# Fourth norms of four units on ScalarE, and new straight-line orders of all engines behind the experts

## The chip, the cores and the metric

One core of a Trainium2 chip. The metric is the device time of one execution in microseconds (us), the median of the runs. A profile is one execution of its own; its times are in us from the start of the span. PE is TensorE, DVE is VectorE, ACT is ScalarE, POOL is GpSimd, SP is SyncE.

## The reference, cut to what matters

The input is x, 2 x 1024 tokens of width 256, and a short context. Four blocks follow one another, each on the layer norm (mean and variance over the 256 columns) of the running x, each added back to x:

```
x = x + cross_attention(layernorm(x), ctx, mask)          # 16 heads, 77 keys
x = x + experts(layernorm(x))                             # 16 tokens a group compete for 64 expert slots
x = x + layernorm(x) @ W1.T + (sum of ctx over its 77 rows) @ W2.T / 77 + b   # "third"
y = layernorm(x)                                          # "fourth"
s = max(abs(y)) / 127                                     # ONE maximum over all 2048 tokens
x = x + (round(y / s) @ int8_weight.T) * s * weight_scale + bias
```

The maximum in the last block is global: no token can be rounded before all 2048 tokens have their fourth norm.

## The kernel before, in words

The 2048 tokens are 16 tiles of 128 tokens, paired into 8 **units** (`NU = 8`) of 256 tokens; x lives in SBUF for the whole kernel as `xres`, and `unit(k)` is [128, 2, 256] of it. Attention fills the first part of the span, the experts the second, to about 173.9 us. The change lies in what comes behind: spreading the experts' rows back to tokens, the third block, the fourth norm, the maximum, and the last product.

Every engine runs a list written out by hand, in order, and waits on semaphores. The steps behind the experts, by engine:

- TensorE, `turn(T, u)` (line 1740): 4 transposes of expert rows into one of four PSUM banks `tb`. `scatter(T)` (1751): 8 small matmul passes that put tile T's rows back to its tokens; it needs both `turn`s of T copied out. `third_turn(u)` (1762): 4 transposes of the third norm. `third(k)` (1772): the third block's product. `fourth_turn(u)` (1782): 4 transposes of the fourth norm. `keep_warm(n, ...)` (1525): n matmuls without a use. Then one product (1864) that turns the per-partition maxima around, and the last product (1878), 8 units, each after its rounded integers.
- ScalarE: `expert_rows` (804), `third_turned` (810), `fourth_turned` (815) copy the turned banks out to SBUF, so that they come free. In the end `a.activation(... Identity, bias=mround)` (871) makes the integers of each unit.
- VectorE: `add_experts(k)` (1221), `third_statistics` and `fourth_statistics` (881, 884: mean and variance), `third_norm` and `fourth_norm` (893: subtract the mean, multiply by rstd, two instructions of 128x256 a unit), `add_third(k)` (1239), `largest(k)` (1257: the maximum of |fourth norm|), then the global maximum, its scale, eight roundings in place in SBUF (1333), and eight output sums (1338).
- GpSimd: `root` (378, 380: rstd = (var + eps) ** -0.5 on 128x2), `add_constants(k)` (508) and `add_last_bias(k)` (517), each one instruction of 128x512 on SBUF alone.

`xn4` has two slots, used by units in turn: `fourth_norm(k)` may write its slot when `fourth_turn(k-2)` is done and `largest(k-2)` has read it. The same holds for `xn3`. `turn_order` fixes which of the four banks each turned block takes: block n may be turned when block n-4 has been copied out, and the copies are in ScalarE's list. The end of TensorE's list before the last product reads

```
fourth_turn(6)
pe.wait_ge(x3_ok, NU)
keep_warm(16, ident)
fourth_turn(7)
keep_warm(4, ident)
pe.wait_ge(am_ok, 1)
mm(pW[0][:, 0:P], am_row[:, :], ident, ...).then_inc(amax_p, 1)
keep_warm(10, ident)
```

where `x3_ok` counts `add_third` and `am_ok` says that VectorE has the per-partition maxima. VectorE's roundings wait for the scale, and for ScalarE's copies of all turned fourth norms.

Of the kernel before, what the change touches and what calls it, by code (L numbers as in the profile page):

```python
# [34 lines left out]
P = 128  # L35
# [22 lines left out]
BIG = 2.0 ** 100  # L58
ROUND = 1.5 * 2.0 ** 23
# [33 lines left out]
def build(nc, x, ctxT, maskT, WqT, WkT, WvT, bv, WoT, bo, ctrl, f1, f2, fbias, WT, Wb, w8T,  # L93
# [4 lines left out]
    with ExitStack() as ctx:  # L98
# [60 lines left out]
        def early(words):  # L159
# [38 lines left out]
        rstd = sb("rstd", [P, 4, TB])  # L198
        mx = sb("mx", [P, 2, H])
# [44 lines left out]
            ("rows", 0, 0), ("rows", 0, 1), ("rows", 1, 0), ("rows", 1, 1), ("rows", 2, 0), ("rows", 2, 1),  # L244
            ("rows", 3, 0), ("rows", 3, 1), ("rows", 4, 0), ("rows", 4, 1), ("rows", 5, 0), ("rows", 5, 1),
            ("third", 0), ("rows", 6, 0), ("rows", 6, 1), ("rows", 7, 0), ("rows", 7, 1), ("rows", 8, 0),
            ("rows", 8, 1), ("rows", 9, 0), ("rows", 9, 1), ("third", 1), ("third", 2), ("rows", 10, 1),
            ("rows", 10, 0), ("rows", 11, 1), ("rows", 11, 0), ("rows", 12, 1), ("rows", 12, 0),
            ("rows", 13, 1), ("rows", 13, 0), ("fourth", 0), ("third", 3), ("third", 4), ("rows", 14, 0),
            ("rows", 14, 1), ("rows", 15, 0), ("rows", 15, 1), ("third", 5), ("fourth", 1), ("third", 6),  # L250
            ("fourth", 2), ("third", 7), ("fourth", 3), ("fourth", 4), ("fourth", 5), ("fourth", 6),
# [4 lines left out]
        def integers(k):  # L256

            return [xh, xl][k % 4 // 2][:, k % 2 * 2 * D:(k % 2 + 1) * 2 * D]

# [51 lines left out]
        p1_p, x3_ok, cadd_ok = (sem(n) for n in ("p1_p", "x3_ok", "cadd_ok"))  # L311
        am_ok, amax_p, scale_ok, badd_ok, rnd_ok, xq_ok = (
# [53 lines left out]
        def _(pool):  # L366
# [143 lines left out]
            def fourth_root(k):  # L510
                root(2 + k % 2, 2, st4, k + 1, rs4_ok)

            def add_last_bias(k):

                pool.wait_ge(s8_in, 32)
                pool.wait_ge(xn4_ok, k + 1)
                g.tensor_tensor(unit(k), unit(k), b8_s.unsqueeze(1).to_broadcast([P, 2, D]), ALU.add).then_inc(badd_ok, 1)
# [3 lines left out]
            third_root(1)  # L521
            third_root(2)
            add_constants(1)
# [29 lines left out]
        def _(act):  # L553
# [257 lines left out]

            def fourth_turned(u):
# [7 lines left out]
            expert_rows(1, 1)  # L820
            expert_rows(2, 0)
            expert_rows(2, 1)
# [10 lines left out]
            expert_rows(7, 1)  # L833
            expert_rows(8, 0)
            expert_rows(8, 1)
            expert_rows(9, 0)
            expert_rows(9, 1)
            third_turned(1)
            third_turned(2)
            expert_rows(10, 1)  # L840
            expert_rows(10, 0)
            expert_rows(11, 1)
            expert_rows(11, 0)
            expert_rows(12, 1)
            expert_rows(12, 0)
            expert_rows(13, 1)
            expert_rows(13, 0)
            fourth_turned(0)
            third_turned(3)
            third_turned(4)  # L850
            expert_rows(14, 0)
            expert_rows(14, 1)
            expert_rows(15, 0)
            expert_rows(15, 1)
# [3 lines left out]
            third_turned(7)  # L858
            fourth_turned(2)
            fourth_turned(3)  # L860
# [13 lines left out]
        def _(dve):  # L874
# [367 lines left out]
            def fourth_statistics(k):  # L1242
                dve.wait_ge(x3_ok, k + 1)
                after(dve, xn4_ok, k - 1)
                statistics(2 * k, 2, 2 + k % 2, st4)

            def fourth_norm(k):
# [4 lines left out]
                own.settle()  # L1252
                normed(2 * k, 2, 2 + k % 2, lambda t: xn4[:, k % 2, t * D:(t + 1) * D], xn4_ok)

            def largest(k):
                dve.wait_ge(xn4_ok, k + 1)
                own.did(v.tensor_reduce(am[:, k:k + 1], xn4[:, k % 2, :], X, ALU.max, apply_absolute_value=True))
# [6 lines left out]
            add_experts(2)  # L1264
            third_statistics(2)
            third_norm(1)
# [5 lines left out]
            third_statistics(3)  # L1272
            largest(0)
            add_experts(4)
            third_statistics(4)
            add_third(1)
            fourth_statistics(1)
            third_norm(3)
            add_third(2)
            fourth_norm(1)  # L1280
            fourth_statistics(2)
            largest(1)
            third_norm(4)
            add_experts(5)
# [31 lines left out]
            own.settle()  # L1316
# [25 lines left out]
        def _(pe):  # L1342
# [433 lines left out]
            def fourth_turn(u):  # L1776
                k, m = turns["fourth", u]
                pe.wait_ge(xn4_ok, u + 1)
# [11 lines left out]
            scatter(0)  # L1790
            turn(2, 0)
            turn(2, 1)
# [5 lines left out]
            turn(4, 1)  # L1798
            scatter(3)
            turn(5, 0)  # L1800
            turn(5, 1)
            scatter(4)
            third_turn(0)
            turn(6, 0)
# [3 lines left out]
            turn(7, 0)  # L1808
            turn(7, 1)
            scatter(6)  # L1810
            turn(8, 0)
            scatter(7)
            turn(8, 1)
            turn(9, 0)
            turn(9, 1)
            third_turn(1)
# [110 lines left out]
```

## Time and profile before

| | |
|---|---|
| median of 3 runs | 241.66 us (241.24 to 242.75) |
| the profiled execution's own time | 243.28 us |
| its span | 241.2 us |
| mean granted TensorE clock | 0.986 of 2.4 GHz |
| PE busy / DVE busy / ACT busy / POOL busy | 225.3 / 192.0 / 135.2 / 97.3 us |

The span is what the profiler saw between the first and the last instruction; the execution's own time has some 2 us more around it. Busy shares are averages over stages with different limits; the change is behind 173.9 us, and only that stretch is read closely. In a timeline, instructions of one kind back to back are merged: "1.38 ... x4" is the time of four together.

### The profile page before, as it was taken

To read this page: it belongs to the slowest core of one execution; us is meant where nothing else is said; L and a number is where in the kernel's file an instruction comes from. 1 tells how busy PE (TensorE), PEld (TensorE's weight loads), DVE (VectorE), ACT (ScalarE), POOL (GpSimd) and SP (SyncE) were. 2 spreads that over 40 slices of the span, in tenths; PEclk is the share of its full clock that TensorE was granted. 3 is DMA by queue.
4 is the path that set the end of the run, shared out by engine and by line. 5 is a ranking of instruction groups with operands and counts; after the bars stand their busy time and mean duration, and the time that the engine had idled before them with its cause. 6 is when DMAs were issued, how large, how long until landed. Compare 5 with 4: busy or idle time off the path is not lost.

```text
span 241.2 us, 5761 instructions
## 1 busy us (share of the span) xinstructions
PE 225.3 (93%) x2148; PEld 178.1 (74%) x2148; DVE 192.0 (80%) x393; ACT 135.2 (56%) x245; POOL 97.3 (40%) x131
## 2 busy tenths in 40 slices
PE   8499999999999999999999979999899999995984
PEld 6368887878687677867776549999867687784784
DVE  3489999999999898999899601368627889899694
ACT  2425557475556758586654873268875736423280
POOL 1142622210515516364375850002024849989300
PEclk9889999999999999999999999999999999999799
DMA  6990000000000000000009994010000000000037
GB/s 189 267 319 16 1 3 0 0 4 0 3 0 3 4 0 1 3 0 3 1 23 329 427 422 196 3 46 3 3 0 3 1 1 3 0 0 3 0 104 245
DMA packets 10207, 15.86 MB, mean 66 GB/s; under 512 B 1809, under 2 KB 8645, under 8 KB 9669
## 3 DMA queue, kind: packets, MB, share of 16 engines
q1 hardware_dynamic: 9277, 14.70, 17.7%
q10 hardware_dynamic: 904, 0.80, 1.1%
q8 instruction: 17, 0.28, 0.5%
q14 instruction: 9, 0.07, 0.1%
HBM read 13.40 MB, written 2.10 MB: 64 GB/s over the span
## 4 chain that ended last, share of the span: by engine, by line
PE 82%; DVE 7%; DMA 3%; ACT 2%; issue 2%; POOL 2%; ACTq 1%; DVEq 0%; POOLq 0%
PE pW L1422 6%; PE pS L1397 6%; PE pS L1740 6%; PE pS L1709 6%; PE pS L1386 5%; PE pS L1727 5%; PE pS L1364 4%; PE pS L1382 4%; PE pS L1751 3%; PE pS L1436 3%; PE pS L1878 3%; DMA sel<-in_repeatI 3%; PE pW L1772 3%; PE pW L1364 3%; PE pW L1478 2%; PE pS L1478 2%
## 5 line engine op out<-in xcount | busy, mean ns | idle before, releaser
L560 ACT COPY arena<-pS 128x512 f32<-128x512 f32 (+2 forms) x59 | 29.9, 525 | 19.0 <-PE pS L1397 11.1
L881 DVE BATCH_NORM_STATS2 st<-xres 128x6 f32<-128x256 f32 x64 | 23.8, 414 | 6.9 <-DMA xres<-in_x 6.5
L893 DVE TENSOR_SCALAR arena<-xres,mv,rstd 128x256 f32<-128x256 f32 x64 | 25.7, 444 | 2.2 <-POOL rstd L380 1.4
L804 ACT COPY arena<-pS 128x512 f32<-128x512 f32 x32 | 17.3, 591 | 13.5 <-PE pS L1740 13.0
L586 ACT ACTIVATE arena<-arena 128x1232 f32<-128x1232 f32 x16 | 19.8, 1235 | 8.6 <-DVE arena L940 8.6
L380 POOL TENSOR_TENSOR rstd<-var,mhalf 128x2 f32<-128x2 f32 x32 | 23.2, 727 | 2.7
L929 DVE TENSOR_REDUCE mx<-pS 128x16 f32<-128x1232 f32 x16 | 22.9, 1430 | 0.9 <-PE pS L1386 0.8
L378 POOL TENSOR_SCALAR var<-mv 128x2 f32<-128x2 f32 x32 | 7.8, 245 | 38.7 <-DVE mv L884 38.7
L940 DVE TENSOR_TENSOR arena<-pS,mx 128x1232 f32<-128x1232 f32 x16 | 23.0, 1438 | 0.2
L948 DVE TENSOR_REDUCE sm<-arena 128x16 f32<-128x1232 f32 x16 | 22.4, 1408 | 0.0
L424 POOL TENSOR_TENSOR bd<-arena,cst 128x512 fp32r<-128x512 f32 x16 | 16.6, 1050 | 13.3 <-ACT arena L560 12.4
L411 POOL COPY arena<-rinv 128x512 f32<-128x512 f32 x8 | 4.9, 612 | 35.9 <-DVE rinv L954 35.9
L1212 DVE TENSOR_SCALAR arena<-pS,fb_s 128x128 f32<-128x128 f32 x16 | 4.5, 344 | 18.3 <-PE pS L1709 18.3
L1397 PE MATMUL pS<-cst,arena 128*128 128x128 f32 x117 | 18.5, 277 | 0.1
L1740 PE MATMUL pS<-cst,sel 128*128 128x128 f32 x128 | 17.3, 277 | 0.9 <-DVE sel L1217 0.9
L1740 PEld LDWEIGHTS pS<-cst,sel 128*128 128x128 f32 x128 | 14.2, 141 | 5.3 <-issue 3.7
L1397 PEld LDWEIGHTS pS<-cst,arena 128*128 128x128 f32 x117 | 13.6, 141 | 3.9 <-issue 3.0
L560 ACT COPY arena<-pW 128x512 f32<-128x512 f32 (+2 forms) x21 | 10.9, 521 | 9.4 <-PE pW L1397 5.2
L1772 PE MATMUL pW<-w_s,arena 128*128 128x256 f32 x64 | 15.4, 384 | 0.2 <-ACT arena L810 0.2
L1422 PE MATMUL pW<-arena 128*32 128x256 f32 x256 | 15.5, 382 | 0.0
L1709 PE MATMUL pS<-sel,arena 128*64 128x128 f32 x256 | 14.2, 273 | 1.0 <-ACT sel L560 1.0
L1709 PEld LDWEIGHTS pS<-sel,arena 128*64 128x64 f32 x256 | 14.0, 137 | 1.4 <-issue 1.4
(131 smaller groups left out, 514.3 us busy)
## 6 DMA issues: line engine op xcount, KB each, us to landing
arena<-in_f SPq DMA_DIRECT2D x8, 512.0 KB, 7.6
arena<-in_f SPq DMA_DIRECT2D x4, 1024.0 KB, 14.9
out<-xres SPq DMA_DIRECT2D x8, 256.0 KB, 2.2
xres<-in_x SPq DMA_DIRECT2D x7, 256.0 KB, 7.7
xres<-in_x SPq DMA_DIRECT2D x2, 128.0 KB, 2.8
sel<-in_WkT ACTq DMA_DIRECT2D x1, 256.0 KB, 3.7
arena<-in_WqT ACTq DMA_DIRECT2D x1, 256.0 KB, 6.8
sel<-in_WvT SPq DMA_DIRECT2D x1, 256.0 KB
```

The costliest lines, as they stand in the source:

```text
L380: g.tensor_tensor(rstd[:, n, 0:tiles], var[:, n, 0:tiles], mhalf[:, 0:tiles], ALU.pow).then_inc(done, 1)
L560: a.copy(dst, src(wb[k])).then_inc(work_out[k], 1)
L881: own.did(v.bn_stats(st6[:, n, t, :], xres[:, T + t, :]))
L893: ins = v.tensor_scalar(dst(t), xres[:, T + t, :], mv[:, n, t, 0:1], rstd[:, n, t:t + 1], ALU.subtract, ALU.mult)
L929: own.did(v.tensor_reduce(by_head(mx[:, T % 2, :]), heads(pS4[:, :, 0:BK]), X, ALU.max))
L940: v.tensor_tensor(probability(T), heads(pS4[:, :, 0:BK]), by_head(mx[:, T % 2, :]).unsqueeze(3).to_broadcast([P, JR, HB, NK]), ALU.subtrac ...
L948: own.did(v.tensor_reduce(by_head(sm[:, T % 2, :]), probability(T), X, ALU.add))
L1397: ins = tp(wb[k][:, i * P:(i + 1) * P], prob[:, T % 2, c * P:(c + 1) * P], ident)
L1422: ins = mm(pAV[32 * j:32 * j + 32, o * Q:(o + 1) * Q], vb[:, u // UB, (2 * j + o) * 2 + n, :], probT[:, u % 2, chunk_at(j, o, n), :], star ...
L1709: ins = mm(banks[u % 4][h * F:(h + 1) * F, i * P:(i + 1) * P], f1_s[:, c, e, :], selT[:, c, e, :], start=(c == 0), stop=(c == C - 1))
L1740: ins = tp(tb[k][:, n * D + c * P:n * D + (c + 1) * P], interT[:, c, g0:g0 + 2, :].rearrange("p g e -> p (g e)"), ident)
L1772: ins = mm(pW[k % 2][:, t * D:(t + 1) * D], xn3T[:, k % 2, c, t * P:(t + 1) * P], w1_s[:, c, :], start=(c == 0), stop=(c == C - 1))
```

## The change

1. `ACT_FOURTH = (4, 5, 6, 7)`: for these units VectorE no longer applies the fourth norm. GpSimd computes, behind rstd, mean * rstd and then its negative (`shift4`), two more instructions on 128x2 with a wait before each. ScalarE applies rstd * x + shift in two activations of 128x256 a unit (`fourth_norm` in its list). It signals `xn4a_ok`, and `fourth_ready` picks the right semaphore for whoever reads.
2. `largest` counts on a semaphore of its own, `largest_ok`; whoever writes an `xn4` slot waits for it.
3. The lists of all four engines and `turn_order` are in a new order behind the experts. Among it: `largest(4)` moves behind `fourth_statistics(7)`; `add_last_bias(1)` to `(7)` move on GpSimd behind all roots; TensorE runs `third(4)` behind the last scatter, `fourth_turn(2)` behind `third_turn(7)`.

```diff
+ACT_FOURTH = (4, 5, 6, 7)
...
+        def fourth_ready(eng, k):
+
+            if k in ACT_FOURTH:
+                eng.wait_ge(xn4a_ok, ACT_FOURTH.index(k) + 1)
+            elif k >= 0:
+                eng.wait_ge(xn4_ok, len([u for u in range(k + 1) if u not in ACT_FOURTH]))
...
             def fourth_root(k):
-                root(2 + k % 2, 2, st4, k + 1, rs4_ok)
+                if k not in ACT_FOURTH:
+                    root(2 + k % 2, 2, st4, k + 1, rs4_ok)
+                else:
+                    n = 2 + k % 2
+                    root(n, 2, st4, k + 1, pool_s)
+                    own.n += 1
+                    own.settle()
+                    own.did(g.tensor_tensor(shift4[:, k % 2, 0, :], mv[:, n, 0:2, 0], rstd[:, n, 0:2], ALU.mult))
+                    own.settle()
+                    g.tensor_scalar(shift4[:, k % 2, 1, :], shift4[:, k % 2, 0, :], -1.0, None, ALU.mult).then_inc(rs4_ok, 1)
...
             third_root(0)
             add_constants(0)
             third_root(1)
+            add_constants(1)
             third_root(2)
-            add_constants(1)
             fourth_root(0)
             add_last_bias(0)
             add_constants(2)
             third_root(3)
             fourth_root(1)
             third_root(4)
-            add_last_bias(1)
+            add_constants(3)
             fourth_root(2)
-            add_constants(3)
             third_root(5)
             add_constants(4)
-            add_last_bias(2)
             third_root(6)
             add_constants(5)
             fourth_root(3)
             add_constants(6)
+            third_root(7)
             fourth_root(4)
+            add_constants(7)
+            fourth_root(5)
+            fourth_root(6)
+            fourth_root(7)
+            add_last_bias(1)
+            add_last_bias(2)
             add_last_bias(3)
-            third_root(7)
-            fourth_root(5)
             add_last_bias(4)
-            add_constants(7)
-            fourth_root(6)
             add_last_bias(5)
-            fourth_root(7)
             add_last_bias(6)
             add_last_bias(7)
...
+            def fourth_norm(k):
+                n = 2 + k % 2
+                act.wait_ge(rs4_ok, k + 1)
+                if k >= 2:
+                    b, m = turns["fourth", k - 2]
+                    act.wait_ge(turn_p[b], m)
+                    act.wait_ge(largest_ok, k - 1)
+                for t in range(2):
+                    ins = a.activation(xn4[:, k % 2, t * D:(t + 1) * D], xres[:, 2 * k + t, :], ACT.Identity,
+                                       bias=shift4[:, k % 2, 1, t:t + 1], scale=rstd[:, n, t:t + 1])
+                ins.then_inc(xn4a_ok, 1)
...
             third_turned(6)
             third_turned(7)
+            fourth_norm(4)
+            fourth_norm(5)
             fourth_turned(2)
+            fourth_norm(6)
+            fourth_norm(7)
             fourth_turned(3)
             fourth_turned(4)
             fourth_turned(5)
...
             def fourth_statistics(k):
                 dve.wait_ge(x3_ok, k + 1)
-                after(dve, xn4_ok, k - 1)
+                fourth_ready(dve, k - 2)
                 statistics(2 * k, 2, 2 + k % 2, st4)
...
             add_third(3)
             third_norm(5)
             fourth_statistics(3)
+            add_experts(7)
+            third_norm(6)
+            third_statistics(7)
             add_third(4)
-            third_norm(6)
             fourth_statistics(4)
-            add_experts(7)
+            third_norm(7)
             fourth_norm(3)
-            third_statistics(7)
             add_third(5)
             fourth_statistics(5)
-            third_norm(7)
-            fourth_norm(4)
             largest(3)
             add_third(6)
-            largest(4)
             fourth_statistics(6)
-            fourth_norm(5)
             add_third(7)
             fourth_statistics(7)
-            fourth_norm(6)
+            largest(4)
             largest(5)
-            fourth_norm(7)
             largest(6)
             largest(7)
...
+            turn(15, 1)
+            scatter(14)
+            turn(15, 0)
+            third_turn(4)
+            fourth_turn(1)
+            scatter(15)
+            third_turn(5)
             third(4)
-            turn(15, 0)
-            turn(15, 1)
-            third_turn(5)
-            scatter(14)
-            scatter(15)
-            fourth_turn(1)
+            third_turn(6)
             third(5)
-            third_turn(6)
-            fourth_turn(2)
             third(6)
             third_turn(7)
+            fourth_turn(2)
             fourth_turn(3)
+            third(7)
             fourth_turn(4)
-            third(7)
             fourth_turn(5)
             fourth_turn(6)
             pe.wait_ge(x3_ok, NU)
```

## Rows read from the trace of the kernel before

**Rows 1.** Windows, one late stretch: busy us by engine, granted clock (PEclk), DMA share, GB/s.
```profile
220.00:226.00 6.00, 4.11 (x21) 3.11 (x22) 5.65 (x15) 1.17 (x2) 4.98 (x6) 0.72 0.01 3
```

**Rows 2.** Chain of waits, TensorE's stretch behind the experts: start us, us, what.
```profile
175.87 0.58 PE pS L1751 x8
...
182.83 0.59 PE pS L1762 x4
183.42 0.44 PE pS L1740 x4
...
185.01 1.73 PE pW L1772 x8
```

**Rows 3.** Chain of waits, the end of the span.
```profile
206.59 0.70 DVE xres L1239
...
223.67 2.88 PE pW L1525 x16
...
227.42 0.24 PE pW L1864 x2
...
229.96 7.92 PE pS L1878 x64
```

**Rows 4.** Timeline of VectorE: start us, us, line, operation, tiles, count.
```profile
209.44 0.73 DVE L893 TENSOR_SCALAR arena<-xres,mv,rstd 128x256 f32<-128x256 f32 x2
210.09 0.74 DVE L881 BATCH_NORM_STATS2 st<-xres 128x6 f32<-128x256 f32 x2
...
211.08 0.69 DVE L1221 TENSOR_TENSOR xres<-xres,pS 128x512 f32<-128x512 f32 x1
...
219.94 0.68 DVE L1239 TENSOR_TENSOR xres<-xres,pW 128x512 f32<-128x512 f32 x1
...
228.49 1.69 DVE L1333 TENSOR_SCALAR arena<-arena,am 128x512 f32<-128x512 f32 x4
```

**Rows 5.** Timeline of TensorE: the last third product and the last turn ahead of the warm-up.
```profile
217.50 1.96 PE L1772 MATMUL pW<-w_s,arena 128*128 128x256 f32 x8
...
222.55 1.11 PE L1782 MATMUL pS<-cst,arena 128*128 128x128 f32 x4 [1.81 <-DVE arena L893]
```

**Rows 6.** Groups by line and form, ScalarE, whole span: busy us, mean ns, idle before.
```profile
L579 ACT ACTIVATE arena<-pS,cst 128x256 f32<-128x256 f32 x8 | 3.4, 474 | 2.9 <-PE pS L1364 2.9
...
L871 ACT ACTIVATE xh<-arena,mround 128x512 fp32r<-128x512 f32 x4 | 2.7, 716 | 1.5 <-DVE arena L1333 1.5
```

**Rows 7.** The same view from 184 us on, GpSimd's small operations.
```profile
L380 POOL TENSOR_TENSOR rstd<-var,mhalf 128x2 f32<-128x2 f32 x15 | 11.0, 734 | 1.3
...
L378 POOL TENSOR_SCALAR var<-mv 128x2 f32<-128x2 f32 x14 | 3.6, 259 | 5.6 <-DVE mv L884 5.6
```

**Rows 8.** Timeline of ScalarE, copies back to back.
```profile
217.31 1.57 ACT L815 COPY arena<-pS 128x512 f32<-128x512 f32 x3
```

**Rows 9.** Windows of half a microsecond: TensorE's clock falls and comes back.
```profile
222.00:222.50 0.50, 0.00 (x0) 0.00 (x0) 0.50 (x3) 0.00 (x0) 0.42 (x1) 0.94 0.00 0
...
225.50:226.00 0.50, 0.50 (x5) 0.36 (x4) 0.43 (x3) 0.00 (x0) 0.41 (x1) 0.64 0.00 0
```

**Rows 10.** Timeline of VectorE, two norms of the attention stage.
```profile
125.86 2.54 DVE L893 TENSOR_SCALAR arena<-xres,mv,rstd 128x256 f32<-128x256 f32 x2
```

**Rows 11.** Timeline of GpSimd, the same stretch.
```profile
125.85 1.04 POOL L424 TENSOR_TENSOR bd<-arena,cst 128x512 fp32r<-128x512 f32 x1
126.98 1.27 POOL L402 TENSOR_TENSOR xl<-arena,xh 128x512 fp32r<-128x512 f32 x1
```

**Rows 12.** Timeline of GpSimd, the last biases.
```profile
222.75 1.27 POOL L517 TENSOR_TENSOR xres<-xres,arena 128x512 f32<-128x512 f32 x1
224.64 1.27 POOL L517 TENSOR_TENSOR xres<-xres,arena 128x512 f32<-128x512 f32 x1 [0.62 <-DVE arena L893]
```

**Rows 13.** Timeline of VectorE, the last norm and the last two reductions.
```profile
223.23 1.26 DVE L893 TENSOR_SCALAR arena<-xres,mv,rstd 128x256 f32<-128x256 f32 x2
224.41 1.27 DVE L1257 TENSOR_REDUCE am<-arena 128x1 f32<-128x512 f32 x2
```

More of the change, by code:

```diff
@@ L243, in build @@
         turn_order = (
-            ("rows", 0, 0), ("rows", 0, 1), ("rows", 1, 0), ("rows", 1, 1), ("rows", 2, 0), ("rows", 2, 1),
+            ("rows", 0, 0), ("rows", 0, 1), ("rows", 1, 0), ("rows", 1, 1), ("rows", 2, 1), ("rows", 2, 0),
             ("rows", 3, 0), ("rows", 3, 1), ("rows", 4, 0), ("rows", 4, 1), ("rows", 5, 0), ("rows", 5, 1),
[L246 to L251, printed above, removed]
+            ("rows", 6, 0), ("third", 0), ("rows", 7, 0), ("rows", 6, 1), ("rows", 7, 1), ("third", 1),
+            ("rows", 8, 1), ("rows", 9, 1), ("rows", 8, 0), ("rows", 9, 0), ("third", 2), ("rows", 10, 0),
+            ("rows", 10, 1), ("rows", 11, 0), ("rows", 11, 1), ("rows", 12, 0), ("rows", 12, 1),
+            ("rows", 13, 1), ("third", 3), ("rows", 13, 0), ("fourth", 0), ("rows", 14, 1), ("rows", 14, 0),
+            ("rows", 15, 1), ("rows", 15, 0), ("third", 4), ("fourth", 1), ("third", 5), ("third", 6),
+            ("third", 7), ("fourth", 2), ("fourth", 3), ("fourth", 4), ("fourth", 5), ("fourth", 6),
             ("fourth", 7))
@@ L833, in _ @@
             expert_rows(7, 1)
+            third_turned(1)
+            expert_rows(8, 1)
             expert_rows(8, 0)
-            expert_rows(8, 1)
+            expert_rows(9, 1)
             expert_rows(9, 0)
-            expert_rows(9, 1)
-            third_turned(1)
             third_turned(2)
@@ L841, in _ @@
             expert_rows(10, 0)
+            expert_rows(11, 0)
             expert_rows(11, 1)
-            expert_rows(11, 0)
+            expert_rows(12, 0)
             expert_rows(12, 1)
-            expert_rows(12, 0)
             expert_rows(13, 1)
+            third_turned(3)
             expert_rows(13, 0)
             fourth_turned(0)
-            third_turned(3)
+            expert_rows(14, 1)
+            expert_rows(14, 0)
+            expert_rows(15, 1)
+            expert_rows(15, 0)
             third_turned(4)
[L851 to L854, printed above, removed]
             third_turned(5)
@@ L1251, in fourth_norm @@
                     dve.wait_ge(turn_p[b], m)
-                own.settle()
+                after(dve, largest_ok, k - 1)
                 normed(2 * k, 2, 2 + k % 2, lambda t: xn4[:, k % 2, t * D:(t + 1) * D], xn4_ok)
             def largest(k):
-                dve.wait_ge(xn4_ok, k + 1)
-                own.did(v.tensor_reduce(am[:, k:k + 1], xn4[:, k % 2, :], X, ALU.max, apply_absolute_value=True))
+                fourth_ready(dve, k)
+                v.tensor_reduce(am[:, k:k + 1], xn4[:, k % 2, :], X, ALU.max, apply_absolute_value=True).then_inc(largest_ok, 1)
             add_experts(0)
@@ L1264, in _ @@
             add_experts(2)
+            third_norm(1)
             third_statistics(2)
-            third_norm(1)
             add_third(0)
@@ L1272, in _ @@
             third_statistics(3)
+            add_third(1)
             largest(0)
+            fourth_statistics(1)
             add_experts(4)
+            third_norm(3)
             third_statistics(4)
-            add_third(1)
-            fourth_statistics(1)
-            third_norm(3)
+            fourth_norm(1)
             add_third(2)
-            fourth_norm(1)
+            largest(1)
             fourth_statistics(2)
-            largest(1)
+            add_experts(5)
             third_norm(4)
-            add_experts(5)
             third_statistics(5)
@@ L1790, in _ @@
             scatter(0)
+            turn(2, 1)
             turn(2, 0)
-            turn(2, 1)
             scatter(1)
@@ L1798, in _ @@
             turn(4, 1)
+            turn(5, 0)
             scatter(3)
-            turn(5, 0)
             turn(5, 1)
+            turn(6, 0)
             scatter(4)
             third_turn(0)
-            turn(6, 0)
+            turn(7, 0)
             scatter(5)
```

38 lines of the change are left out of this document (19 added, 19 removed).

## The prediction, made before the changed kernel ran

> **What bounds the kernel now.** I read the page's shares first, then the stretch behind the experts by windows, then the chain of waits, then each engine's timeline. The reader should see in the chain where the limit changes hands: behind the experts it is TensorE without a gap until 206.5 us, and from the `add_third` at 206.59 VectorE [rows 3], with one step on TensorE at 222.55 [rows 5]. From 220 to 226 us TensorE is busy only 4.11 of 6 us and its mean granted clock is 0.72 [rows 1]. Then the chain is TensorE's again, but for a poor reason: 16 warm-up matmuls take 2.88 us from 223.67, the last `fourth_turn` stands behind them, and the product that turns the maxima starts at 227.42 [rows 3]. VectorE had the maxima ready about 226.1: its last two reductions end at 224.41 + 1.27 = 225.68 [rows 13], and two small ones follow. After 227.42 the tail is fixed: scale, first rounding at 228.49 [rows 4], first integers, 7.92 us of last product from 229.96 [rows 3].
>
> So the change is worth what it moves in three things: when `add_third(7)` is done (call it E, before 219.94 + 0.68 = 220.6 [rows 4]), when the warm-up starts, and what runs beside the roundings.
>
> **TensorE up to the last third product.** Prices from the chain: scatter 0.57, a turn 0.44, a turn behind a scatter 0.59, a third product 1.73 [rows 2]. At 175.87 four turns are done in either order. Up to the end of `third(7)` the new list has 40 turns (28 of rows, 8 third, 4 fourth), 16 scatters, each with a turn behind it, and 8 third products: 40 x 0.44 + 16 x 0.57 + 16 x 0.15 + 8 x 1.73 = 43.0, so 218.83 if nothing is waited for. I followed each of its waits with the prices below; the tightest, `scatter(15)` and `third(7)` behind ScalarE's copies, still have 0.26 us. Before, `third(7)` ended at 217.50 + 1.96 = 219.46 [rows 5], so the new order gains at most 0.6 us here. Backwards from 218.83 (three third products, and four turns), `third(4)` ends at 211.88.
>
> **VectorE from there.** Prices, from start to start: a norm 0.65, statistics with their aggregates 0.99 [rows 4], a sum that its own statistics wait for 0.72 (219.94 plus 0.68 and a small gap), a `largest` 0.60 (1.27 for two that overlap) [rows 13]. From 212.01, 0.13 behind `third(4)`, the new list has `add_third(4)`, statistics, `third_norm(7)`, `fourth_norm(3)`, `add_third(5)`, statistics, `largest(3)`, `add_third(6)`, statistics: 3 x 0.72 + 3 x 0.99 + 2 x 0.65 + 0.60 = 7.03, so `add_third(7)` starts at 219.05, just behind `third(7)`, and E = 219.8. That is 0.9 us earlier: two norms (1.3 us) and one `largest` (0.6) left this stretch, and later starts take half of it back.
>
> **The norms on ScalarE.** GpSimd's root costs 0.22 to 0.26 plus 0.73 [rows 7]; the two additions are small operations at 0.3 each with their waits, 0.6 a unit. Roots 4 to 6 are hidden: root 6 ends at 220.7. No row shows this activation from SBUF with both a scale and an offset. The nearest are the 128x256 one from PSUM with an offset, 0.474, and the 128x512 one from SBUF, 0.716 [rows 6]. Two of 256 columns cost 0.7 at least and 1.3 at most; I take 0.9, nearer the first row, which has the shape. A copy between others costs 0.49 (three in 1.57) [rows 8]. `fourth_norm(6)` may not overwrite its slot before `largest(4)`, which now stands behind `fourth_statistics(7)`: 219.8 + 1.0 + 0.6 = 221.4. That wait ends last: ScalarE's norm 6 is done at 222.3, and `fourth_turn(6)` starts at 222.35 where it started at 222.55. So of the 0.9 us only 0.2 is left: **the norm left VectorE, but the chain still passes through VectorE's queue to give the slot back**. Behind waiting `fourth_norm(6)` and `(7)` on ScalarE queue the copies of turned units 3 to 7; norm 7 ends near 223.4, four copies at 0.49 by 225.4, in time.
>
> VectorE itself is then done earlier: `largest(7)` by 224.1 and the maxima by 224.5, against 226.1. This 1.6 us is not cashed. TensorE idles from 219.7 to 222.35, longer than the 1.81 us of before [rows 5], at whose end its clock was on the way to the low level (0.94 in the half microsecond to 222.50) and came back only about 225.9 [rows 9]. I expect the same: `fourth_turn(6)` plus 16 warm-up matmuls take 4.0 us as before (222.55 to 226.55), and the turning product starts at 227.2 instead of 227.42.
>
> **The last biases beside the roundings.** This is the new cost. Before, GpSimd's seven late `add_last_bias` are spread out and the last ends at 225.91 [rows 12]. Now seven stand behind root 7, which ends about 222.4; at 1.25 each (1.27 overlapping) the last ends near 231.2. VectorE's roundings start at 228.3. What such a pair does to each other the trace shows: two norms issued beside GpSimd's 128x512 instructions take 2.54 us instead of 0.73 [rows 10], and end just after GpSimd's end, at 127.04 and 128.40; GpSimd's second began 0.09 after its first ended, with VectorE's second still waiting [rows 11]. Norm 7 of before paid the same: 1.26 instead of 0.73, while a bias ran from 222.75 to 224.02; the two `largest` beside the next bias took their usual time [rows 12, 13]. A rounding is the same instruction on SBUF alone, 128x512, and runs at 0.40 each (1.69 for four) [rows 4], where a `largest` of as many columns takes 0.60: it and the norm are of one kind, the `largest` of another. So I expect each rounding to wait for one bias, in turn, 1.33 us apart: with biases ending at 228.65, 229.95 and 231.35, roundings 0, 1 and 2 end at 228.85, 230.15 and 231.55. Integers 2 take 0.05 + 0.73 more, the product of unit 2 starts at 232.45 and six units at 0.99 (7.92 / 8) end at 238.4. Before they ended at 229.96 + 7.92 = 237.88. **Net +0.5 us.** The eight output sums, 0.75 each, start behind the roundings, near 233.6; product 4 needs the first of them at 234.4, just in time.
>
> The Trainium skill, SBUF — State Buffer, section "Who interferes with whom", states this more strictly: a `tensor_scalar` of VectorE in its two-port mode and a GpSimd instruction exclude each other for the whole instruction, whichever issued first, and a `tensor_reduce` never takes part. The rows agree on who waits; they show GpSimd losing only about 0.13 us a turn. By the page's rule GpSimd would lose a whole rounding each time, the biases would end 0.5 us later and the forecast would be 0.5 us higher, in the range anyway.
>
> **The rivals.**
> - The roundings don't wait (working in place, it is not held as a norm is, or GpSimd gives way). For: no row shows a rounding beside GpSimd. Against: the held norms [rows 10, 13]. Then only the 0.2 us of the turning product stays: 241.4.
> - TensorE's clock stays at the high level through the wait. The 16 warm-ups then take 1.8 us, the turning product starts at 225.4, roundings from 226.5; four roundings wait for biases, the fourth ends at 231.6, product 3 starts at 232.5 and the end is 237.45: 0.4 us less than before, 241.2. With no wait in the roundings as well it would be 2 us, 239.7. Against it: the idle stretch is longer than the one that lost the clock.
> - The new order packs TensorE and VectorE better than my walk (each of 100 prices is uncertain by hundredths), E comes 1 us earlier still and `largest(4)` with it: 240.4 or less.
> - Slower: TensorE starves in the last product. It stands idle 1.2 us before unit 0 and 0.35 before units 1 and 2, where before it had no gap between units. If the clock falls in there, a unit costs 1.93 instead of 0.99; three such units are +2.8 on top of +0.5: 245. It decides from the point where the granted clock in 229 to 233 us is below 1. Against it: before, the clock held across a gap of about 1.2 us ahead of the product at 229.96 [rows 3].
> - The change not doing what it says: if ScalarE were late with norm 4, `fourth_statistics(6)` would wait for it; it has 0.2 us to spare (norm 4 ends near 217.8), so this costs tenths.
>
> **How the numbers follow.** The profiled execution took 243.28 with a span of 241.2; the forecast for one like it is 243.8. Against the median of 241.66 it is 242.1. Chances: forecast 0.52, no wait in the roundings 0.15, clock kept 0.10 (a fifth of it the 2 us case), better packing 0.11, slower by starving or by a stall that I missed 0.12. Within 1%, 2.4 us, is about what a measurement of this kernel can tell from no change. Most of the first three and half of the packing case are within it: faster 0.09, same 0.80, slower 0.11. The range, 240.3 to 243.7, takes in the rounding rival, the page's stricter lock, the activation's upper price (+0.4) and part of the packing; 0.1 is left out on each side.
>
> **What the changed profile should show.** `add_third(7)` starting at 219 to 219.3; ScalarE's norm 6 waiting for a `TENSOR_REDUCE` of VectorE; a low clock from about 222.5; the turning product near 227.2; roundings at line 1333's successor with a mean well above 0.48, each ending just behind a bias of GpSimd; gaps of TensorE between the first three units of the last product. Wrong if the roundings keep 0.48, if the clock holds, or if TensorE waits between 176 and 218 us.

## The result, and the profile after

The changed kernel takes 243.19 us (median of 19, 242.22 to 245.59), the kernel before 241.09 us beside it (median of 19): ratio 1.0105, 95% interval 1.0083 to 1.0127. It is slower by 1%, 2.1 us between the medians, where +0.45 us was forecast; the time lies in the range of 240.3 to 243.7.

The two profiled spans are alike, 241.2 and 241.1 us, and mislead: in this profile the changed kernel comes to its first turn behind the experts 1.81 us earlier (172.13 against 173.94), by nothing that the change touches; a second profile of the kernel before has it at 171.79. So both are read from that first turn on; "stretch" below is the time from it to the end of the span. In the table, times are us behind the first turn; "forecast" is the prediction's time less 173.94. Two rows need a word. The forecast had the maxima ready at 224.5, the end of the copy of their row, which takes 0.23 alone; the table gives its start. The turning product is given by the timeline, which has it 0.16 ahead of the chain of waits in both kernels, so the forecast's 227.2 is set back by as much.

| behind the first turn | before | forecast | after |
|---|---|---|---|
| `add_third(7)` starts | 46.00 | 45.1 | 45.04 |
| `fourth_turn(6)` starts | 48.61 | 48.4 | 48.83 |
| copy of the row of maxima starts | 51.97 | 50.3 | 50.71 |
| turning product starts | 53.3 | 53.1 | 53.6 |
| first rounding starts | 54.55 | 54.4 | 54.85 |
| eight roundings take | 3.27 | about 5.3 | 5.17 |
| last product ends | 63.9 | 64.5 | 65.4 |
| span ends | 67.26 | 67.8 | 68.97 |

The stretch is 1.7 us longer than in the first profile of before (67.26) and 1.56 longer than in the second (67.41).

The changed kernel's chain of waits, start and length in us, answers to [rows 3]:

```profile
207.79 0.70 DVE xres L1256
...
216.81 1.10 ACT arena L839 x2
...
219.04 0.67 DVE am L1292
...
219.81 1.10 ACT arena L839 x2
...
220.96 0.66 PE pS L1813 x4
221.62 2.92 PE pW L1556 x16
...
225.90 0.24 PE pW L1895 x2
...
228.28 1.50 DVE arena L1364
...
229.81 0.73 ACT xh L906
...
230.58 6.99 PE pS L1909 x56
```

The reader should see the step at 219.04: a `largest` of VectorE (L1292), and behind it the two norms on ScalarE (L839) and only then `fourth_turn(6)` at 220.96. That is `largest(4)` giving the slot back. Then come the 16 warm-ups, 2.92 us from 221.62 on. VectorE has its row of maxima from 223.27 on, and the turning product starts 2.5 us later. TensorE's own timeline, which answers to [rows 5], gives the wait with what ended it:

```profile
217.96 0.66 PE L1813 MATMUL pS<-cst,arena 128*128 128x128 f32 x4 [0.56 <-ACT arena L839]
220.96 0.66 PE L1813 MATMUL pS<-cst,arena 128*128 128x128 f32 x4 [2.34 <-ACT arena L839]
221.45 3.08 PE L1556 MATMUL pW<-cst 128*128 128x256 bf16 x16
```

It idled 2.34 us ahead of `fourth_turn(6)`, where it was 1.81 before. Its clock, in windows with the granted clock third from the right, answers to [rows 9]: high until 222.0, at the low level (0.5 of 2.4 GHz) for most of the warm-ups, and on its way back in 225 to 226.

```profile
221.50:222.00 0.50, 0.50 (x8) 0.45 (x6) 0.20 (x2) 0.50 (x2) 0.50 (x2) 1.00 0.00 0
222.00:222.50 0.50, 0.50 (x5) 0.37 (x3) 0.50 (x1) 0.50 (x2) 0.50 (x1) 0.51 0.00 0
...
225.00:226.00 1.00, 1.00 (x9) 0.84 (x8) 0.00 (x0) 0.58 (x1) 1.00 (x2) 0.79 0.00 0
```

What is new is at the roundings. First VectorE's timeline with all eight merged, then single ones (the first two, and one of the six behind them), then GpSimd's last two biases:

```profile
217.17 0.69 DVE L1274 TENSOR_TENSOR xres<-xres,pW 128x512 f32<-128x512 f32 x1
218.00 0.75 DVE L916 BATCH_NORM_STATS2 st<-xres 128x6 f32<-128x256 f32 x2
...
222.84 0.43 DVE L1350 COPY am_row<-am 128x128 f32<-128x128 f32 x1
...
226.98 5.17 DVE L1364 TENSOR_SCALAR arena<-arena,am 128x512 f32<-128x512 f32 x8
```

```profile
226.98 1.38 DVE L1364 TENSOR_SCALAR arena<-arena,am 128x512 f32<-128x512 f32 x1
228.28 1.49 DVE L1364 TENSOR_SCALAR arena<-arena,am 128x512 f32<-128x512 f32 x1
...
230.09 0.48 DVE L1364 TENSOR_SCALAR arena<-arena,am 128x512 f32<-128x512 f32 x1
```

```profile
226.82 1.26 POOL L536 TENSOR_TENSOR xres<-xres,arena 128x512 f32<-128x512 f32 x1
228.03 1.45 POOL L536 TENSOR_TENSOR xres<-xres,arena 128x512 f32<-128x512 f32 x1
```

Rounding 0 began while a bias ran from 226.82 to 228.08 and ended at 228.36; rounding 1 waited for the next bias, to 229.48, and ended at 229.77; the others take 0.48 each; four back to back overlap to 1.69 in [rows 4]. The last bias took 1.45 instead of 1.27.

ScalarE's and GpSimd's new operations, groups from 205 to 232 us (busy us, mean ns, idle before):

```profile
L839 ACT ACTIVATE arena<-xres,shift,rstd 128x256 f32<-128x256 f32 x8 | 4.3, 591 | 2.3 <-DVE am L1292 1.4 <-POOL shift L530 0.9
...
L530 POOL TENSOR_SCALAR shift<-shift 128x2 f32<-128x2 f32 x4 | 0.9, 233 | 0.3
...
L528 POOL TENSOR_TENSOR shift<-mv,rstd 128x2 f32<-128x2 f32 x4 | 0.8, 194 | 0.3
```

### The profile page after: what moved, and what is told of

It reads as the page before. It is cut to its first block, busy times and chain, and to the rows that moved or that the text cites. A ratio compares the mean times of both kernels' runs of the same rounds, so it can differ in the third digit from the quotient of the medians.

```text
span 241.1 us, 5763 instructions
## 1 busy us (share of the span) xinstructions
PE 225.5 (94%) x2148; PEld 177.7 (74%) x2148; DVE 190.6 (79%) x385; ACT 139.0 (58%) x253; POOL 99.0 (41%) x139
## 4 chain that ended last, share of the span: by engine, by line
PE 82%; DVE 5%; POOL 3%; DMA 3%; ACT 2%; issue 2%; SPq 2%; DVEq 0%; POOLq 0%; ACTq 0%
PE pS L1771 7%; PE pW L1453 6%; PE pS L1428 6%; PE pS L1740 6%; PE pS L1417 5%; PE pS L1758 5%; PE pS L1782 4%; PE pS L1413 4%; PE pS L1467 3%; DMA xres<-in_x 3%; PE pS L1909 3%; PE pW L1395 3%; PE pW L1803 3%; PE pW L1509 2%; PE pS L1509 2%; PE pW L1428 2%
## 5 line engine op out<-in xcount | busy, mean ns | idle before, releaser
L928 DVE TENSOR_SCALAR arena<-xres,mv,rstd 128x256 f32<-128x256 f32 x56 | 22.2, 440 | 1.8 <-POOL rstd L390 1.4
L1771 PE MATMUL pS<-cst,sel 128*128 128x128 f32 x128 | 18.1, 279 | 0.9 <-DVE sel L1252 0.9
```

The costliest lines, as they stand in the source:

```text
L928: ins = v.tensor_scalar(dst(t), xres[:, T + t, :], mv[:, n, t, 0:1], rstd[:, n, t:t + 1], ALU.subtract, ALU.mult)
L1771: ins = tp(tb[k][:, n * D + c * P:n * D + (c + 1) * P], interT[:, c, g0:g0 + 2, :].rearrange("p g e -> p (g e)"), ident)
```

## The experiments

All were timed beside the kernel before on their own chip, so medians of different experiments are best compared by their ratios. "Stretch" is from the first turn to the end of the profiled span; the two columns behind it say when, in us behind the first turn, the last rounding and TensorE's last product end; the last column is what the eight roundings take.

| kernel | median us | ratio to before, interval | stretch | last rounding ends | last product ends | roundings |
|---|---|---|---|---|---|---|
| changed | 243.19 | 1.0105 (1.0083 to 1.0127) | 68.97 | 60.02 | 65.43 | 5.17 |
| biases_after_rounding | 241.19 | 1.0029 (0.9999 to 1.0059) | 67.46 | 57.94 | 64.05 | 3.26 |
| warm_early | 242.69 | 1.0058 (1.0032 to 1.0084) | 68.64 | 59.64 | 64.51 | 7.10 |
| both_mended | 238.94 | 0.9885 (0.9849 to 0.9922) | 65.28 | 55.81 | 61.93 | 3.26 |
| both_mended_2 | 239.29 | 0.993 (0.9903 to 0.9957) | 65.24 | 55.78 | 61.89 | 3.26 |
| warm_six | 242.93 | 1.0116 (1.0091 to 1.0141) | 68.79 | 59.83 | 64.70 | 6.07 |
| before_late_biases | 244.93 | 1.0195 (1.0159 to 1.0232) | 69.17 | 60.37 | 65.79 | 5.03 |
| before_warm_early | 240.68 | 0.9971 (0.9945 to 0.9997) | 66.34 | 56.86 | 62.97 | 3.26 |
| norms_back | 244.95 | 1.0146 (1.0106 to 1.0187) | 70.49 | 60.97 | 67.09 | 4.02 |
| norms_back_mended | 241.57 | 0.9999 (0.9974 to 1.0024) | 66.84 | 57.38 | 63.50 | 3.26 |
| norm7_back | 239.97 | 0.9963 (0.9937 to 0.9989) | 66.19 | 56.35 | 62.46 | 3.26 |
| before_again | one run | | 67.41 | 57.91 | 64.01 | 3.27 |
| before, first profile | | | 67.26 | 57.82 | 63.93 | 3.27 |

**Biases out of the roundings' way** (biases_after_rounding).

```diff
             add_last_bias(5)
+            pool.wait_ge(rnd_ok, NU)
             add_last_bias(6)
             add_last_bias(7)
```

> The changed kernel, but GpSimd waits for all eight roundings before its last two of the late biases, so that only the first five (done before the roundings start) can stand beside anything of VectorE that matters. Theory A (a rounding is held while a 128x512 bias of GpSimd runs): the eight roundings take about 3.3 us instead of 5.17, the first integers come 1 us earlier, TensorE has no gap between units 0 and 1 of the last product, and the kernel is 1.0 to 1.4 us faster than the changed one, so about 1 us over the kernel before. Rival B (the roundings are slow for another reason, or it doesn't matter for the end): same time as the changed one, within 0.3 us.

VectorE's roundings, and GpSimd's biases in two groups, the second behind them:

```profile
226.22 3.26 DVE L1365 TENSOR_SCALAR arena<-arena,am 128x512 f32<-128x512 f32 x8
```

```profile
220.09 6.17 POOL L536 TENSOR_TENSOR xres<-xres,arena 128x512 f32<-128x512 f32 x5
229.55 2.55 POOL L536 TENSOR_TENSOR xres<-xres,arena 128x512 f32<-128x512 f32 x2 [3.29 <-DVE arena L1365]
```

One added wait takes 1.5 us off the stretch, and what the median lies above that of the kernel before falls from 2.1 us to 0.7. Theory A holds: the held roundings are nearly the whole loss.

**The biases' move alone, in the kernel before** (before_late_biases): biases 1 to 5 leave their places among the roots and stand behind root 7; biases 6 and 7 stood there already.

```diff
-            add_last_bias(1)
...
             fourth_root(7)
+            add_last_bias(1)
+            add_last_bias(2)
+            add_last_bias(3)
+            add_last_bias(4)
+            add_last_bias(5)
             add_last_bias(6)
             add_last_bias(7)
```

> The kernel before with one part of the change alone: last biases 1 to 7 stand on GpSimd behind all roots. Theory A: seven biases run from about 223 to 231.6 (in the time of the first profile), two or three of the eight roundings end just behind one of them, the roundings take over 5 us instead of 3.3, and the kernel is 1.0 to 1.5 us slower than before. Rival B: roundings are not held, the time is that of before within 0.3 us. Rival C: the earlier roots bring VectorE forward and win back what the roundings lose: faster than before.

```profile
220.75 8.88 POOL L517 TENSOR_TENSOR xres<-xres,arena 128x512 f32<-128x512 f32 x7
```

```profile
221.23 2.21 DVE L893 TENSOR_SCALAR arena<-xres,mv,rstd 128x256 f32<-128x256 f32 x2
223.36 1.26 DVE L1257 TENSOR_REDUCE am<-arena 128x1 f32<-128x512 f32 x2
...
224.86 1.02 DVE L1319 COPY am_row<-am 128x128 f32<-128x128 f32 x1
...
227.27 5.03 DVE L1333 TENSOR_SCALAR arena<-arena,am 128x512 f32<-128x512 f32 x8
```

It costs 1.8 us in the stretch, and 1.95% in the timed runs, 4.4 us between the medians: more than the 1.0 to 1.5 us of the theory. The direction is clear, the size in the timed runs is not explained. Part of it is seen here: beside the seven biases not only the roundings are held (5.03) but norm 7, whose two instructions are the only ones of L893 that take 2.21 together, and the copy of the row of maxima (1.02 instead of 0.23). The two `largest` behind it take their usual 1.26. Its median lies 1.9 us above its own profiled run; what those other executions did more isn't shown.

**Fewer warm-ups** (warm_six).

```diff
-            keep_warm(16, ident)
+            keep_warm(6, ident)
```

> The changed kernel with 6 warm-up matmuls instead of 16 ahead of the last fourth turn; 10 matmuls without a use are left out. Theory A (TensorE's own list, not VectorE or ScalarE, sets when the maxima are turned, so VectorE's earlier maxima are not cashed): the turning product starts 1.5 to 1.9 us earlier, four roundings instead of two are held by the biases, and the end comes 0.5 to 1.9 us earlier. Rival B: the turning product has to wait for something else that is as late; same time. Rival C: with fewer matmuls TensorE's clock is still at the low level in the last product, where a unit costs up to 1.93 us instead of 0.99: slower than the changed kernel by 1 us or more.

The turning product starts 1.1 us earlier (52.5), not 1.5 to 1.9: the clock was low sooner, and `fourth_turn(6)` took 0.99 us instead of 0.66. Four roundings are held instead of two, and the last of the eight ends nearly where it did (59.83 against 60.02). Stretch 68.79 against 68.97, less than the 0.5 us that theory A asked at least; ratio to before 1.0116 against 1.0105.

TensorE's last product does end 0.7 us earlier, at 64.70, and the kernel doesn't follow. The reason stands behind it. The eight output sums stand behind all roundings in VectorE's list, and each starts a transfer of 256 KB to memory. Here are the windows with the busy share of the DMA engines second from the right, of the kernel before and of the changed one:

```profile
237.00:238.00 1.00, 0.87 (x8) 0.67 (x6) 0.79 (x2) 0.00 (x0) 0.00 (x0) 1.00 0.85 279
```

```profile
237.00:238.00 1.00, 0.56 (x5) 0.36 (x3) 0.80 (x2) 0.00 (x0) 0.00 (x0) 1.00 1.04 343
```

and the time from a transfer's issue to its landing, before, changed and warm_six:

```profile
DMA to landing us min/median/max: 2.1/2.2/2.3
```

```profile
DMA to landing us min/median/max: 2.2/2.7/3.2
```

```profile
DMA to landing us min/median/max: 2.2/3.0/3.2
```

Before, each sum waits for its product, one a 0.96 us, and the transfers have gaps. Where the roundings end late, the products are ready, the sums run back to back 0.68 us apart, and the transfers queue: at 343 GB/s one takes about 0.76 us (an estimate, 256 KB by that rate). In changed, warm_six and warm_early the span ends 8.95, 8.96 and 9.00 us behind the last rounding, though the last product ends at 65.4, 64.7 and 64.5 (in before_late_biases, with roundings held too, it is 8.80). So the late biases pin the roundings' end, the roundings' end pins the transfers, and a faster front is not cashed. No experiment moved the transfers by themselves.

**Warm-ups into the wait** (warm_early), and **both** (both_mended, and again as both_mended_2).

```diff
-            fourth_turn(6)
             pe.wait_ge(x3_ok, NU)
-            keep_warm(16, ident)
+            keep_warm(14, ident)
+            fourth_turn(6)
+            keep_warm(2, ident)
             fourth_turn(7)
```

both_mended has in GpSimd's list as well

```diff
             add_last_bias(3)
+            pool.wait_ge(rnd_ok, NU)
             add_last_bias(4)
```

> The changed kernel with 14 of the 16 warm-up matmuls moved ahead of fourth turn 6, into TensorE's 2.3 us of waiting, and 2 behind it (16 in both). Theory A: the clock stays at 1.00 in nearly all executions, the turning product starts 2 to 2.4 us earlier (about 51.3 us behind the first turn, right behind the maxima, instead of 53.6); but the roundings then begin beside the third or fourth bias and four of them are held, until 57.4 as before, so the end comes 1.5 to 2 us earlier than in the changed kernel: 0.5 to 1 us over the kernel before. Rival B: the held roundings take all of it back, the same time as changed.

> The changed kernel with both: 14 warm-ups ahead of fourth turn 6, and GpSimd waiting for the eight roundings behind its third late bias. Theory A: roundings take 3.3 us and start at about 52.4 us behind the first turn; the stretch from the first turn to the end is about 65.2 us instead of 69.0, so 3.5 us faster than changed and 1 to 2 us faster than before. Rival B: biases 4 to 7, now behind the roundings, come too late for the output sums and the gain is under 2.5 us.

> The mended changed kernel once more (14 warm-ups ahead of fourth turn 6; GpSimd waits for the roundings behind its third late bias), to stand on the same chip as the next two. Theory: 238.9 us within 0.5 and a stretch of 65.3 us from the first turn to the end.

In warm_early the turning product starts at 51.3, 2.3 us earlier as expected, and the gain of the stretch is 0.3, not 1.5 to 2: theory A missed at the end, and rival B is nearly what came. VectorE's roundings, and windows with the granted clock third from the right:

```profile
224.50 7.10 DVE L1364 TENSOR_SCALAR arena<-arena,am 128x512 f32<-128x512 f32 x8
```

```profile
220.00:224.00 4.00, 2.54 (x21) 2.15 (x22) 2.38 (x6) 4.00 (x9) 3.87 (x5) 1.00 0.01 2
...
228.00:230.00 2.00, 2.00 (x11) 2.00 (x12) 2.00 (x3) 0.72 (x1) 1.72 (x2) 0.59 0.00 0
230.00:232.00 2.00, 2.00 (x12) 2.00 (x12) 2.00 (x6) 1.96 (x4) 0.00 (x0) 0.56 0.00 0
```

The clock is high in 220 to 224, as expected, but it falls in the last product, 228 to 232, with TensorE busy all that time: it had stood idle for 2.00 us ahead of unit 0, and units 1 to 3 wait for held roundings. That was the mechanism of the prediction's slower rival, come about in another kernel, but not its price: the last product still ends 0.9 us earlier than in changed (64.51), and the end of the kernel is again that of the transfers, 9.00 us behind the last rounding. With both edits neither happens. TensorE and VectorE of both_mended:

```profile
220.66 0.66 PE L1814 MATMUL pS<-cst,arena 128*128 128x128 f32 x4 [0.81 <-ACT arena L840]
...
223.10 0.42 PE L1897 MATMUL pW<-cst,am_row 128*128 128x128 f32 x2
```

```profile
224.37 3.26 DVE L1365 TENSOR_SCALAR arena<-arena,am 128x512 f32<-128x512 f32 x8
```

Stretch 65.28 against the expected 65.2. All six executions of both_mended have a granted clock of 1.0, and seven of the eleven of both_mended_2 one of 0.998 or more. It beats both kernels: 1.15% under before, and 0.7% where both were timed again on another chip. Taken from the changed kernel the two mendings alone are worth 1.5 and 0.3 us of stretch, together 3.7: each fault hides what mending the other is worth. (The wait for the roundings stands behind bias 5 in the one, behind bias 3 in the other, as the roundings start earlier there.)

**The same warm-ups in the kernel before** (before_warm_early), the edit as above.

> The kernel before with the same move of the warm-ups, nothing else. Theory A (norms on VectorE leave it 1 us behind the changed order at the maxima, and this only counts once TensorE's list no longer hides it): the turning product starts right behind the maxima at about 52.3 us instead of 53.4, the clock stays, and it is 1 us faster than before but 0.7 to 1.2 us slower than the changed kernel with both mended. Rival B: no difference to the mended changed kernel; then the norms on ScalarE are worth nothing.

The turning product starts at 52.26, and the stretch is 66.34: 0.9 to 1.1 us under before, 1.1 us over both_mended. The medians say 0.5 us under before and 1.7 over both_mended. Theory A holds.

**The norms back on VectorE** (norms_back), with ScalarE's four calls gone and VectorE's list as below, and the same mended (norms_back_mended).

```diff
-ACT_FOURTH = (4, 5, 6, 7)
+ACT_FOURTH = ()
...
             largest(3)
+            fourth_norm(4)
             add_third(6)
             fourth_statistics(6)
+            fourth_norm(5)
             add_third(7)
             fourth_statistics(7)
             largest(4)
+            fourth_norm(6)
             largest(5)
+            fourth_norm(7)
             largest(6)
             largest(7)
```

norms_back_mended has the warm-ups as above, and in GpSimd's list

```diff
             fourth_root(5)
+            add_last_bias(1)
             fourth_root(6)
+            add_last_bias(2)
             fourth_root(7)
+            fourth_ready(pool, 7)
             add_last_bias(3)
+            pool.wait_ge(rnd_ok, NU)
             add_last_bias(4)
```

> The new orders with all eight fourth norms on VectorE (norms 4 and 5 behind largest(3) and fourth_statistics(6), 6 and 7 behind largest(4) and largest(5)). In the changed kernel the third sum of unit 7 came 45.0 us behind the first turn and fourth turn 6 started at 48.8; here VectorE has 1.3 us more in front of that sum, but no ScalarE step behind largest(4). Theory A (what sets the end is the give-back of the slot, TensorE's list and the held roundings, not where the norm is applied): fourth turn 6 at 48.6 to 48.9, and the same time as the changed kernel within 0.5 us. Rival B (the norms on ScalarE are worth what they took from VectorE, 2.6 us): slower than the changed kernel by 1 us or more. Rival C (they cost): faster by 1 us or more.

> All eight fourth norms on VectorE in the new orders, with both mendings: biases 1 and 2 in GpSimd's gaps behind roots 5 and 6, bias 3 behind norm 7, 4 to 7 behind the roundings; 14 warm-ups ahead of fourth turn 6. So neither norms nor roundings stand beside a bias. Theory A (in norms_back it was the held norms 6 and 7, 0.95 and 1.08 us, and not VectorE's load alone, that made it slower): maxima at 52.0 us behind the first turn against 50.7 with the norms on ScalarE and 54.5 in norms_back; 1.0 to 1.6 us slower than the mended changed kernel. That is then what the norms on ScalarE are worth. Rival B: same time as the mended changed kernel (worth nothing); rival C: over 2.5 us slower (the load on VectorE is all that counts).

Theory A of norms_back missed: it is slower than changed by 1.5 us of stretch, as its rival B said, but not for B's reason alone. Norms 6 and 7 in it, and in the mended kernel:

```profile
221.00 1.68 DVE L924 TENSOR_SCALAR arena<-xres,mv,rstd 128x256 f32<-128x256 f32 x2
...
223.41 1.81 DVE L924 TENSOR_SCALAR arena<-xres,mv,rstd 128x256 f32<-128x256 f32 x2
```

```profile
220.74 0.73 DVE L926 TENSOR_SCALAR arena<-xres,mv,rstd 128x256 f32<-128x256 f32 x2
...
222.21 0.73 DVE L926 TENSOR_SCALAR arena<-xres,mv,rstd 128x256 f32<-128x256 f32 x2
```

The late biases hold the norms too, and not only the roundings. With the biases out of the way the norms take 0.73 again, the maxima come at 52.5 (theory A said 52.0), and the kernel is 1.6 us of stretch and 2.3 us of median behind both_mended. That is what the norms on ScalarE are worth in these orders, once nothing takes it back (the two kernels differ in the places of biases 1 to 3 too, but in neither is a norm or a rounding held). At 66.84 this order is also no better than before_warm_early with the old one (66.34): no gain of the new orders by themselves is seen.

**Norm 7 alone back** (norm7_back): both_mended with `ACT_FOURTH = (4, 5, 6)`, `fourth_norm(7)` behind `largest(5)` on VectorE, bias 1 behind it, and GpSimd's wait for the roundings behind bias 2.

> The mended changed kernel with norm 7 alone back on VectorE, behind largest(5), and GpSimd's bias 1 waiting for it (and its biases 3 to 7 behind the roundings). Theory: for the last unit the way over ScalarE (two more small GpSimd operations, 0.55 us, and 1.10 us of activations instead of 0.73) is longer than VectorE's; maxima at 50.2 us instead of 50.7, and 0.3 to 0.6 us faster than the mended changed kernel. Rival: VectorE's two reductions between make it later; same or slower.

```profile
222.76 1.25 DVE L1352 COPY am_row<-am 128x128 f32<-128x128 f32 x1
...
235.16 0.75 DVE L1371 SCALAR_TENSOR_TENSOR xres<-pS,am,xres 128x512 f32<-128x512 f32 x1 [0.49 <-POOL xres L536]
```

A miss, 0.9 us of stretch slower than both_mended. The maxima were ready 0.27 us earlier, but the copy of their row was held by a bias (1.25 instead of 0.23), and with five biases behind the roundings the last output sum waited 0.49 us for the last of them. Whether VectorE's way would be the shorter one without these two stays open.

**The kernel before once more** (before_again).

> The kernel before once more, as it is, for a second profile. Theory A: the stretch from the first turn behind the experts to the end of the span is 67.3 us as in the first profile, within 0.5, and the clock falls for 3.4 us about 49 us behind the first turn. Rival B: in other executions the clock does not fall there and the stretch is 1 us shorter or more; then part of the slowdown that was measured is a clock that the kernel before keeps more often.

The stretch repeats, 67.41, and in this profile the clock fell too. But not always: of 68 executions of the kernel before, timed beside the experiments on three chips, 16 had a granted clock of 0.997 or more, with a median span of 238.1 us, and 47 had 0.990 to 0.996, with 239.2. Of 19 executions of the changed kernel, timed apart from these 68, none reached 0.997.

## Why the prediction was right, and where its sizes were off

- **TensorE up to the last third product, VectorE up to `add_third(7)`**: right to 0.1 us (45.04 against 45.1), with TensorE busy without a gap from 174 to 216.9 us of the span. Counting the lists by row prices was good enough for 45 us of work.
- **The norms on ScalarE**: the place was right (`largest(4)` gives the slot back last), two prices were not. Two activations took 1.09 to 1.10, not 0.9: the longer row of the two was the nearer one. And from the start of `add_third(7)` to that of norm 6 lay 2.64 us instead of 2.35; 0.1 of it is `fourth_statistics(7)` waiting until 218.0 for norm 5. So `fourth_turn(6)` came 0.4 us later than forecast, and 0.2 later than before instead of 0.2 earlier.
- **Warm-ups and clock**: right. The idle stretch lost the clock, and warm_six and warm_early, where the turning product came 1.1 and 2.3 us earlier, show that TensorE's list hid VectorE's earlier maxima. What the sum left out: it compared with a profile in which the clock fell, while in a quarter of its executions the kernel before keeps it and is about 1 us shorter. The changed kernel never did in 19. By these counts, which were not taken side by side, an estimate is 0.3 us of the mean (16 of 68 times 1.1 us).
- **Last biases beside the roundings**: the mechanism was right, each rounding held for one bias, in turn, with the biases ending at 57.35 (forecast 57.4). The term, "net +0.5 us", was too small: the last product ended 1.5 us later than before. This is where the prediction failed in size. It had three roundings held, unit 2 starting at 58.5 and six units behind it. The roundings began 0.5 us later than forecast, beside the last bias but one, so only two were held: unit 1 started at 58.45, just as late, with seven units behind it. One unit is 1.0 us. **When the biases' end pins the last held rounding, a later start of the roundings costs a whole unit of the last product**, and the 0.5 us lost ahead became 1.0. GpSimd lost little, as the rows had shown: seven biases took 8.80 us, and not a whole rounding more for each that was held, so the stricter lock that the prediction weighed didn't show.
- **The output transfers**: left out of the forecast, which took the last product as the end. From VectorE's last sum to the end of the span it took 2.75 us instead of 2.54, and the transfers landed in up to 3.2 us instead of 2.3: the last 0.2 us. It also bounds the bold sentence above. The forecast had the last rounding end at 59.6, near warm_early's 59.64; by the 8.95 to 9.00 us between the last rounding and the end in three kernels that gives about 68.6 (an estimate), and not 67.8. Even with three roundings held and the last product done at 64.5, most of the 1.2 us above the forecast would have come: warm_six and warm_early have such an early last product, and their stretches are 68.8 and 68.6.

Sum along the chain: 0.5 forecast, 1.0 for the unit and 0.2 at the end are 1.7, the measured difference of the stretches; the clock adds about 0.3 by the estimate above. That meets the 2.1 between the medians; the ratio with its interval says 2.0 to 3.1 us, so some more may be lost in executions that no profile shows.

Of the rivals, "the roundings don't wait" fell with the changed profile, and again in biases_after_rounding, before_late_biases and warm_six. "TensorE starves in the last product" didn't occur in the changed kernel; in warm_early the clock fell there, without the price that was feared. "Clock kept" and "better packing" did not occur. There is some luck in the time: 242.1 us is missed by 1.1, the change itself by 1.65, as the median of three runs that the forecast started from was 0.6 above that of 19. The range held although the term of the roundings was too small and the transfers were left out.

## What to carry to other kernels

Before moving small independent work of GpSimd to "later, where there is room", look what VectorE does there: eight short roundings with the whole tail behind them were a bad place for seven 1.25 us instructions, and one wait put it right. Work taken off a busy engine is cashed only if the next engine's own straight list lets it through; look for warm-ups and slot give-backs that stand in between. Two faults of this kind can hide each other, so mend both before judging either. And follow the chain to the very end: when the last product is no longer the slowest, the output transfers can be.

## What the runs showed of the hardware

- Not only a `tensor_scalar` waits for GpSimd's 128x512 additions: the 128x128 `tensor_copy` of one column to a row took 0.23 us alone, and 0.43, 1.02 and 1.25 beside them (changed, before_late_biases, norm7_back). A `tensor_reduce` (0.68 each) did not.
- GpSimd is hardly hurt: seven additions took 8.75 us in norms_back, 8.80 in changed, 9.01 with four roundings held (warm_six), 9.20 in warm_early, where the roundings took 7.10.
- Eight output transfers of 256 KB, issued back to back, ran at 343 GB/s with a DMA share of 1.04 (changed, 237 to 238 us), and one then landed up to 3.2 us behind its issue, where it took 2.1 to 2.3 in the kernel before at 279 GB/s and 0.85.
- An activation of 128x256 in SBUF with scale and offset per partition has a mean of 0.591 us, where the one from PSUM with an offset alone had 0.474 [rows 6].
- In warm_early TensorE's granted clock fell inside the last product, after 2.00 us idle ahead of it; in changed it stayed at 1.00 there, after 2.13 us idle. An idle time of this size decides nothing by itself.
